# A graph layer and a mixture of experts on one core: eleven weight pairs in place of ten, unchecked places, three end signals

### What is the reference?

```python
x = x + gnn(layernorm(x), src, dst, edge_weight)     # below
x = x + ffn(layernorm(x))

# gnn
agg = segment_sum(edge_weight[:, None] * x[src], dst, 625)
h = batchnorm((agg + (1 + eps) * x) @ W1 + b1)       # 256 -> 256
h = batchnorm(h @ W2 + b2)

# ffn
topk_logits, topk_idx = top_k(x @ Wr + br, 2)        # of 64 experts
gates = softmax(topk_logits)
for e in range(64):                                  # 256 -> 512 -> 256
    y = relu(x @ W1[e] + b1[e]) @ W2[e] + b2[e]
    out += combine[:, e:e+1] * y
```

### Which lines change?

- The ring holds eleven pairs, and each pair has semaphores of its own. Nine pairs instead of eight have space of their own and are loaded at the start. The space comes from smaller regions, from `vec` and `brow` moved into a shared region, from `ocmp` in bfloat16, and from a descriptor space of 4096 bytes for GpSimd's DMAs.
- The places that TensorE reads per batch are no longer checked against their bounds at run time.
- TensorE's transpose of the vectors and its read of the flag `any_more` (VectorE's too) come before the last batch instead of after it.
- The combine of unit 15 comes before the wait for the last unit's weights instead of inside the last unit.
- The last combine signals after tiles 1, 3 and 4, and VectorE waits for each part.

```diff
-RING = 5
-OWN = 8
+PAIRS = 11
+OWN = 9
...
-            [([1, BLOCKS // 4, EXPERTS], FP32)]])
+            [([1, BLOCKS // 4, EXPERTS], BF16)]])
...
-            for c in range(RING, UNITS):
-
-                sp.wait_ge(s_g1, c - RING + 1)
-                for pair in (2 * c, 2 * c + 1):
+            for c in range(UNITS - PAIRS // 2):
+
+                pairs = [p for p in (2 * c + PAIRS, 2 * c + PAIRS + 1) if p < 2 * UNITS]
+                sp.wait_ge(s_g1, c + 1)
+                for pair in pairs:
                     load_w1(pair)
-                sp.wait_ge(s_g2, c - RING + 1)
-                for pair in (2 * c, 2 * c + 1):
+                sp.wait_ge(s_g2, c + 1)
+                for pair in pairs:
                     load_w2(pair)
...
             for b in range(3, BATCHES):
+                if b == BATCHES - 1:
+                    any_more = dve.value_load(flags[0:1, 1:2], min_val=0, max_val=1)
                 onehots(b, batch(b), b % 2)
-            any_more = dve.value_load(flags[0:1, 1:2], min_val=0, max_val=1)
...
-            dve.wait_ge(s_cb, MAIN)
             for n, (a, b) in enumerate(OUT_T):
+                dve.wait_ge(s_cb, MAIN + n)
...
-                _, places = nc.values_load_multi_w_load_instructions(offs[0:1, cols], engines=[mybir.EngineType.PE], min_val=0,
-                                                                     max_val=(LAST - 1) * 512 + STEP * NT)
+                _, places = nc.values_load_multi_w_load_instructions(
+                    offs[0:1, cols], engines=[mybir.EngineType.PE], min_val=0, max_val=(LAST - 1) * 512 + STEP * NT,
+                    skip_runtime_bounds_check_because="a place comes from a node number, which is clamped below NODES")
...
             for b in range(BATCHES):
+                if b == BATCHES - 1:
+                    pe.wait_ge(s_vec, 96)
+                    pe.wait_ge(s_xwc, NT)
+                    pe.transpose(ps[7][:, 0:NVEC], vec[:, :], idt[0:NVEC, 0:NVEC]).then_inc(s_vt, 1)
+                    any_more = pe.value_load(flags[0:1, 1:2], min_val=0, max_val=1)
                 add_batch(b, slice(b * BATCH, (b + 1) * BATCH), b % 2)
...
-            pe.wait_ge(s_vec, 96)
-            pe.wait_ge(s_xwc, NT)
-            pe.transpose(ps[7][:, 0:NVEC], vec[:, :], idt[0:NVEC, 0:NVEC]).then_inc(s_vt, 1)
-            any_more = pe.value_load(flags[0:1, 1:2], min_val=0, max_val=1)
...
+                    if last and t % 2:
+                        ins.then_inc(s_cb, 1)
                 if tiles[-1] == NT - 1:
                     ins.then_inc(s_cb, 1)
...
-                slot, par = c % RING, c % 2
-                pe.wait_ge(s_w1[slot], loads(c) if c < UNITS else loads(c) + 32)
+                par = c % 2
+                if c == UNITS:
+                    combine(c - 1, (c - 1) % 2)
+                for pair in (2 * c, 2 * c + 1):
+                    pe.wait_ge(s_w1[pair % PAIRS], loads(pair))
                 pe.wait_ge(s_xtc, c + 1)
-                hidden(par, slot)
-                if c >= 1:
+                hidden(c, par)
+                if 1 <= c < UNITS:
                     combine(c - 1, (c - 1) % 2, range(2))
...
-            combine(MAIN - 1, (MAIN - 1) % 2)
+            combine(MAIN - 1, (MAIN - 1) % 2, last=True)
...
-    nc = bacc.Bacc("TRN2", target_bir_lowering=False, num_devices=1)
+    nc = bacc.Bacc("TRN2", target_bir_lowering=False, num_devices=1, dynamic_dma_scratch_size=4096)
```

More of the change, by code:

```diff
@@ L114, in gnn_moe @@
         wrs = sb("wrs", [128, 2, EXPERTS])
-        brow = sb("brow", [1, EXPERTS])
         ones_f = sb("ones_f", [1, 128])
-        vec = sb("vec", [NVEC, 128])
         vecT = sb("vecT", [128, NVEC])
@@ L153, in gnn_moe @@
         oflag = sb("oflag", [1, OVER_UNITS], I32)
-        (AT,), (w1_8, ys, sel) = region("adjacency", NT * NODES + 75, [
+        (AT,), (w1_8, ys, sel) = region("adjacency", NT * NODES, [
             [([128, NT, NODES], FP32)],
@@ L162, in gnn_moe @@
             [([128, 2, 2 * HID], FP32), ([128, 2, 2, 128], FP32)]])
-        (Q,), (HIg,), (pick,) = region("windows", 2 * NODES + 30, [
+        (Q,), (HIg,), (pick,) = region("windows", 2 * NODES, [
             [([EP, 2, BATCH * COLS], BF16)],
@@ L168, in gnn_moe @@
             [([128, 2, NT, NP], FP32)]])
-        (identE, zero), (ocmp,) = region("windows_and_nodes", 10 * EXPERTS + 320, [
+        (identE, zero), (ocmp,) = region("windows_and_nodes", 384, [
             [([128, 128], FP32), ([128, 512], BF16)],
-            [([1, BLOCKS // 4, EXPERTS], FP32)]])
+            [([1, BLOCKS // 4, EXPERTS], BF16)]])
         (w1g, w2g, fb1s, EF, eC, eW), (w2_8,) = region("gnn_parameters", 8 * D, [
@@ L179, in gnn_moe @@
             [([128, 2, 4 * D], FP32)]])
-        (e_src, e_dst, e_f), (Sel, slm, LO, HI, HIt), (hr, hn, iota_t) = region("edge_rows", 2500, [
-            [([EROWS, EP], I32), ([EROWS, EP], I32), ([EROWS, 6, EP], FP32)],
+        (e_src, e_dst, e_f, vec, brow), (Sel, slm, LO, HI, HIt), (hr, hn, iota_t) = region("edge_rows", 2361, [
+            [([EROWS, EP], I32), ([EROWS, EP], I32), ([EROWS, 6, EP], FP32), ([NVEC, 128], FP32), ([1, EXPERTS], FP32)],
             [([NP, TOPK, NT, EXPERTS], FP32), ([NP, NT, EXPERTS], FP32),
@@ L206, in w2r, with w1e, w2e @@
             return w2o[:, pair, :, :] if pair < OWN else (w2_8, w2_9)[pair - OWN]
[L208 to L212, removed]
+        def w1e(c, h):
+            return w1r((2 * c + h // 2) % PAIRS)[:, h % 2, :]
+        def w2e(c, h):
+            return w2r((2 * c + h // 2) % PAIRS)[:, h % 2, :]
         x1 = xs
-        over_slot = MAIN % RING
-        os = w2r(2 * ((MAIN + 1) % RING)).rearrange("p a b -> p (a b)")[0:NP, 0:NT * D].rearrange("p (t d) -> p t d", t=NT)
+        over_xg = MAIN % XG
+        os = w2r((2 * MAIN + 2) % PAIRS).rearrange("p a b -> p (a b)")[0:NP, 0:NT * D].rearrange("p (t d) -> p t d", t=NT)
         banks = ctx.enter_context(nc.psum_tensor("banks", [128, 8 * 512], FP32))
@@ L278, in gnn_moe @@
         s_ovr = sem("overflow_table_ready")
-        s_w1 = [sem(f"w1_loaded{s}") for s in range(RING)]
-        s_w2 = [sem(f"w2_loaded{s}") for s in range(RING)]
+        s_w1 = [sem(f"w1_loaded{s}") for s in range(PAIRS)]
+        s_w2 = [sem(f"w2_loaded{s}") for s in range(PAIRS)]
         s_gp = sem("gate_parts_ready")
@@ L319, in back_rows, with loads @@
             return ps[(7 + t) % 8][0:NP, 0:D]
-        def loads(c):
-            return 32 * (c // RING + 1)
+        def loads(pair):
+            return 16 * (pair // PAIRS + 1 + (pair >= 2 * UNITS))
         OUT_T = [(0, 2), (2, 4), (4, NT)]
@@ L350, in load_w1 @@
             def load_w1(pair):
-                sp.dma_start(w1r(pair % (2 * RING)), f1[:, pair * 2:pair * 2 + 2, :]).then_inc(s_w1[pair // 2 % RING], 16)
+                sp.dma_start(w1r(pair % PAIRS), f1[:, pair * 2:pair * 2 + 2, :]).then_inc(s_w1[pair % PAIRS], 16)
             def load_w2(pair):
-                sp.dma_start(w2r(pair % (2 * RING)), f2[:, pair * 2:pair * 2 + 2, :]).then_inc(s_w2[pair // 2 % RING], 16)
+                sp.dma_start(w2r(pair % PAIRS), f2[:, pair * 2:pair * 2 + 2, :]).then_inc(s_w2[pair % PAIRS], 16)
             for c in range(OWN):
@@ L360, in _ @@
             sp.wait_ge(s_h, 4)
-            for c in range(OWN, 2 * RING):
+            for c in range(OWN, PAIRS):
                 load_w1(c)
@@ L371, in _, with load_over_w1, load_over_w2 @@
             load_w2(OWN + 1)
-            for c in range(RING, UNITS):
-                sp.wait_ge(s_g1, c - RING + 1)
-                for pair in (2 * c, 2 * c + 1):
+            for c in range(UNITS - PAIRS // 2):
+                pairs = [p for p in (2 * c + PAIRS, 2 * c + PAIRS + 1) if p < 2 * UNITS]
+                sp.wait_ge(s_g1, c + 1)
+                for pair in pairs:
                     load_w1(pair)
-                sp.wait_ge(s_g2, c - RING + 1)
-                for pair in (2 * c, 2 * c + 1):
+                sp.wait_ge(s_g2, c + 1)
+                for pair in pairs:
                     load_w2(pair)
[L382 to L386, removed]
+            def load_over_w1(e, c, h):
+                sp.dma_start(w1e(c, h), f1[:, bass.ds(e, 1), :].rearrange("p a f -> p (a f)")).then_inc(s_w1[(2 * c + h // 2) % PAIRS], 16)
+            def load_over_w2(e, c, h):
+                sp.dma_start(w2e(c, h), f2[:, bass.ds(e, 1), :].rearrange("p a f -> p (a f)")).then_inc(s_w2[(2 * c + h // 2) % PAIRS], 16)
             sp.wait_ge(s_ovr, 1)
             for load, freed in ((load_over_w1, s_g1), (load_over_w2, s_g2)):
-                sp.wait_ge(freed, UNITS - RING + 1)
+                sp.wait_ge(freed, (2 * UNITS + 1 - PAIRS) // 2 + 1)
                 for h in range(PER):
                     e = sp.value_load(oexp[0:1, h:h + 1], min_val=0, max_val=EXPERTS - 1)
-                    load(e, UNITS % RING, h)
+                    load(e, UNITS, h)
             any_over = sp.value_load(oflag[0:1, 1:2], min_val=0, max_val=1)
@@ L402, in _ @@
```

(41 more changed lines are left out.)

### What does the profiler show before the change?

How to read it: one execution, slowest core, us unless ns; L and a number is a source line. 1 busy time by engine, 2 the same in 40 slices (tenths; PEclk the granted TensorE clock), 3 DMA queues, 4 the chain that set the end, 5 groups by cost and what they waited for, 6 DMA issues and landing times.

```text
span 256.4 us, 4455 instructions
## 1 busy us (share of the span) xinstructions
PE 207.8 (81%) x1677; PEld 135.2 (53%) x1678; DVE 99.7 (39%) x292; ACT 43.0 (17%) x96; POOL 27.2 (11%) x58
## 2 busy tenths in 40 slices
PE   4633586859968897579999999999999959859881
PEld 1532455536758696425566655555666516425350
DVE  4985364141578268221244443233334302202112
ACT  2003021130231420010221121122212201021010
POOL 5000000000100000750222101222210000000000
PEclk9999998567999979977999999999999997997998
DMA  4999999900170240659999999999999999999903
GB/s 128 292 409 408 411 407 409 389 18 0 13 315 3 102 164 3 213 162 335 417 385 396 408 404 406 403 410 406 404 407 404 408 407 410 410 409 409 360 17 100
DMA packets 21594, 76.69 MB, mean 299 GB/s; under 512 B 2339, under 2 KB 3053, under 8 KB 21572
## 3 DMA queue, kind: packets, MB, share of 16 engines
q1 hardware_dynamic: 20304, 73.26, 73.5%
q0 software_dynamic: 816, 2.23, 2.8%
q10 hardware_dynamic: 452, 0.90, 1.1%
HBM read 75.08 MB, written 1.30 MB: 298 GB/s over the span
## 4 chain that ended last, share of the span: by engine, by line
PE 51%; DVE 16%; SPq 15%; DMA 8%; issue 6%; ACT 2%; DVEq 0%; POOLq 0%; ACTq 0%
PE banks L1235 10%; PE banks L1225 9%; PE banks L1206 8%; SPq L354 7%; SPq L351 6%; DMA w_ring<-in_L_ffn_W 6%; PE banks L1101 5%; PE banks L1045 5%; DVE onehot_sources L714 3%; PE banks L1213 2%; PE banks L1218 2%; PE banks L1058 2%; DVE onehot_sources L710 2%; DMA xn_or_hT<-xf_rows,idx 1%; PE banks L999 1%
## 5 line engine op out<-in xcount | busy, mean ns | idle before, releaser
L1235 PE MATMUL banks<-adjacency,windows 128*125 128x256 f32 x170 | 45.7, 402 | 0.7 <-ACT adjacency L584 0.7
L918 DVE COPY edge_rows<-banks 128x512 f32<-128x512 f32 x17 | 11.8, 692 | 82.2 <-PE banks L1206 82.2
L1235 PEld LDWEIGHTS banks<-adjacency,windows 128*125 128x125 f32 x170 | 30.4, 195 | 19.1 <-issue 15.9
L1206 PE MATMUL banks<-w_ring,onehot_sources 128*32 128x512 f32 x224 | 29.8, 653 | 7.1 <-DMA w_ring<-in_L_ffn_W 6.6
L1225 PE MATMUL banks<-w_ring,edge_rows 128*32 128x256 f32 x448 | 28.8, 400 | 0.7 <-ACT edge_rows L580 0.7
L470 POOL DMA_INDIRECT xn_or_hT<-xf_rows,idx x17 | 18.2, 1068 | 90.2 <-PE banks L1199 55.1
L1045 PE MATMUL banks<-onehot_sources 125*128 125x60 bf16 x240 | 13.2, 225 | 16.8 <-DVE onehot_sources L714 12.9
L580 ACT ACTIVATE edge_rows<-nT_xw 128x512 f32<-128x512 f32 x17 | 10.7, 632 | 77.3 <-DVE nT_xw L912 77.3
L1045 PEld LDWEIGHTS banks<-onehot_sources 125*128 125x128 bf16 x240 | 11.8, 119 | 19.8 <-issue 19.8
L1225 PEld LDWEIGHTS banks<-w_ring,edge_rows 128*32 128x32 f32 x448 | 13.9, 113 | 13.1 <-issue 6.1
L1206 PEld LDWEIGHTS banks<-w_ring,onehot_sources 128*32 128x32 f32 x224 | 7.2, 115 | 19.9 <-issue 10.1
(11 more groups left out here) (194 smaller groups left out, 219.6 us busy)
## 6 DMA issues: line engine op xcount, KB each, us to landing
w_ring<-in_L_ffn_W SPq DMA_DIRECT2D x52, 1024.0 KB, 18.5
w_ring<-in_L_ffn_W SPq DMA_DIRECT2D x8, 512.0 KB, 14.3
adjacency<-in_L_ffn_W SPq DMA_DIRECT2D x3, 1024.0 KB, 18.3
onehot_sources<-in_L_ffn_W SPq DMA_DIRECT2D x3, 1024.0 KB, 19.2
gnn_parameters<-in_L_ffn_W SPq DMA_DIRECT2D x3, 1024.0 KB, 17.9
nT_xw<-in_L_ffn_W SPq DMA_DIRECT2D x3, 1024.0 KB, 18.3
xf_rows<-xn_or_hT SPq DMA_DIRECT2D x1, 640.0 KB
xs<-in_x ACTq DMA_DIRECT2D x1, 560.0 KB
```

The costliest lines, as they stand in the source:

```text
L1206: ins = mm(ps[1][rows, 0:HID], xgT[:, par, k, rows], w1e(slot, h)[:, k * HID:(k + 1) * HID], start=(k == 0), stop=(k == 1))
L1235: ins = mm(total(t), pick[:, par, t, :], ys[:, par, :], start=(isinstance(c, int) and c == 0 and t % 2 == 0), stop=False, skip_group_check ...
```

### How fast was the old version?

| what | value |
|---|---|
| time, median of 3 runs | 260.81 us (259.98 to 260.86) |
| time of the profiled execution | 258.25 us |
| span of the profiled execution | 256.4 us |
| mean granted TensorE clock | 0.938 |
| TensorE matmul busy | 207.8 us (81%) |
| VectorE busy | 99.7 us (39%) |
| ScalarE busy | 43.0 us (17%) |
| GpSimd busy | 27.2 us (11%) |
| read from HBM | 75.08 MB |

### What happened to the run time?

The edit saved 8.8% of the run time.

The changed kernel takes 236.81 us (median of 4 runs, 236.19 to 238.79), against 260.39 us for the kernel before: a ratio of 0.9122, with a 95% interval of 0.9047 to 0.9198. The profiled execution of the changed kernel took 236.72 us; that of the kernel before, 258.25 us, was one of its faster ones, so the spans of the two traces differ by 21.4 us and the medians by 23.6.

A forecast was written before the change was run, and what follows sets the result against it. TensorE's sequencer was taken to bound the adjacency stage, weight loads the expert units. Gains of 6.3 (adjacency), 5.1 (ring), 0.6 and 1.0 us (end) made 13, of which 12 were kept: 249.0 us, range 244.0 to 254.0.

The forecast's parts named there:

- What bounds where: Whole kernel: TensorE's own sequencer paces the adjacency batches until about 53 us; weight loads at 409 GB/s bound from about 112 us.
- The checks: Before the first five adjacency batches: bounds checks estimated at 1.2 us of each 2.65 us gap, 6 us saved.
- The later batches: Next five adjacency batches: xw_product and a transpose already cover most of the gap; 0.3 us each, 1.5 us saved.
- The transpose and the flag read moved ahead of the last batch: End of the adjacency stage: the last batch must wait for ScalarE's copy, costing about 1.2 us net.
- The eleventh pair: Expert weight ring: 2.1 MB loaded while transfers are idle in the middle, 5.1 us less to load behind the restart.
- The combine ahead of the last unit: Last unit: unit 15's combine precedes the wait for the last weights, but copies it covered are exposed; 0.6 us saved.
- The three signals of the last combine: Kernel end: the sums can start after four of the ten matmuls instead of all, 1.0 us saved.
- The small descriptor space: GpSimd's gathers: it may hold them back, so only 12 of the 13 us gain is kept.
- The prediction's way to a slower time: Gathers: 4 KB holds less than one, so each of 17 waits for its predecessor; about 264 us, slower chance 0.04.

### Why was the prediction right in direction and too small?

**The main cause.** The kernel became 23.6 us faster (260.39 to 236.81 us), and 20 to 21 us of that come from one thing: TensorE's reads of the places are no longer checked. With the checks taken out of the old kernel and nothing else changed it took 240.04 us against 260.22, which is 20.2 us; with the checks put back into the new kernel it took 258.24 us, 21.4 more. The prediction gave the adjacency stage 6.3 us of gain, and it brought 16.6.

**What bounds where: right.** The prediction said that TensorE's sequencer, not VectorE, sets the pace of the ten adjacency batches, though the profile named VectorE as the releaser of most of the waits, and that weight loads at 409 GB/s bound the expert units. Both held. What the early stage won reached the units nearly whole: the adjacency closed 16.6 us earlier, and the first unit started 16.4 us earlier.

**The checks: the step that failed.** It estimated that the checks were 1.2 us of a 2.65 us gap, and said that no row splits it. The trace of the new kernel has 160 instructions fewer, 16 per batch, and the gap before batch 1 fell from 2.51 to 0.21 us; with only the checks taken out of the old kernel the count is the same 4295 and the gap 0.23 us, and with the checks put back into the new one they are 4455 and 2.50 us again. So the checks were 2.3 us of the gap, some 0.14 us an instruction. The Trainium skill ("Advanced Engine Details and Errata", Control Flow Timing) gives about 108 ns for a compare-and-branch. If the 16 are of that kind, which no run here shows, they would be 1.7 us by it, an estimate; the measured gap is larger, and decides. Batch 4 started 8.5 us earlier (30.61 to 22.07 us) where 6 were forecast. It is not five times 2.3 us because VectorE, which these batches did not wait for before, now binds two of them: the five gaps fell from 12.2 to 3.6 us in all, and 3.4 of what is left stand ahead of batches 2 and 3 of the new kernel, which start 0.13 us after VectorE's one-hot matrices are made (17.23 and 20.07 us):

```profile
17.36 1.40 PE L1046 MATMUL banks<-onehot_sources 125*128 125x60 bf16 x24 [1.98 <-DVE onehot_sources L713]
20.20 1.41 PE L1046 MATMUL banks<-onehot_sources 125*128 125x60 bf16 x24 [1.44 <-DVE onehot_sources L713]
```

**The later batches: the larger miss.** It said that in the batches with an xw_product (1.86 us) and a transpose the engine's own work already covers most of the gap, and counted 0.3 us each. The first such round of the kernel before, from batch 4 to batch 5, bears that out: 3.69 us of work, 0.36 us idle. The rounds behind it do not (same trace, idle time ahead in brackets; L1045 is the batch, L1058 the xw_product):

```profile
34.65 1.39 PE L1045 MATMUL banks<-onehot_sources 125*128 125x60 bf16 x24 [0.36 <-issue]
38.73 1.09 PE L1045 MATMUL banks<-onehot_sources 125*128 125x60 bf16 x24 [1.17 <-DVE onehot_sources L714]
39.66 1.11 PE L1058 MATMUL banks<-gnn_parameters,nT_xw 128*125 128x256 f32 x4
42.82 1.22 PE L1045 MATMUL banks<-onehot_sources 125*128 125x60 bf16 x24 [1.83 <-DVE onehot_sources L714]
43.86 2.05 PE L1058 MATMUL banks<-gnn_parameters,nT_xw 128*125 128x256 f32 x4
46.84 1.42 PE L1045 MATMUL banks<-onehot_sources 125*128 125x60 bf16 x24 [0.52 <-issue]
```

A round lasted 4.02 to 4.09 us whether its xw_product took 1.11 us or 2.05. So the checked reads set the pace of these rounds too: they run beside the engine's work, and the work was not what the round waited for. Without the checks a round is its work alone, 0.73, 1.13 and 0.23 us for batch, product and transpose. From batch 4 to batch 8 each took 2.25 us on average (22.07 to 31.05 us) in place of 4.06, so four of them gave 7.3 us and not 1.2. The remaining 0.8 us of the 16.6 lie between batch 8 and the end of the stage, where the last checks gone outweigh the moved flag read.

Why the matmuls are slower in some rounds than in others stays open. Stretches of the kernel before (us, busy time of the engines, granted clock, DMA share, GB/s):

```profile
32.00:33.90 1.90, 1.90 (x7) 1.41 (x6) 1.85 (x5) 0.00 (x0) 0.00 (x0) 1.00 1.03 410
39.70:40.60 0.90, 0.90 (x8) 0.75 (x6) 0.73 (x2) 0.00 (x0) 0.00 (x0) 1.00 0.98 391
44.00:46.00 2.00, 2.00 (x7) 1.45 (x6) 1.92 (x5) 0.00 (x0) 0.00 (x0) 0.50 1.03 412
```

At 44 us the granted clock is at its lower level (0.50, 1.2 GHz), which would explain 1.87 us for the four matmuls of an xw_product against 1.13 in the new kernel; at 32 us they took 1.86 us while the record says 1.00. So the recorded clock does not account for it all. The Trainium skill ("TensorE: Matmul & The Clock Gate", Part 1) has the array at 1.2 GHz when it has been idle and at 2.4 GHz when busy. The new kernel, which works through these rounds without gaps and has 1.13 us in four of five, agrees with that; but idle time alone does not decide it, for with the checks put back into the new kernel the xw_product took 1.11 us in three rounds, at a recorded 1.00, two of them with 1.8 us idle before the batch.

**The transpose and the flag read moved ahead of the last batch: right sign.** Forecast as a cost of 1.2 us, read from two traces as 1.6: from the end of the last xw_product to the closing matmul it is 3.37 us in the new kernel and 1.78 us in the old one without checks.

**The eleventh pair: right in kind, a little large.** 2.1 MB at 409 GB/s were to be 5.1 us. The new kernel with ten pairs took 242.09 us, 5.3 us more; that the two agree so closely is partly luck, since 1.6 us of it is a last result at a lower granted clock. The last unit itself started 3.6 us later, or 4.6 counted from the first reload.

**The combine ahead of the last unit: wrong sign.** It was to save 0.6 us, on the ground that TensorE waits for the last weights and has the time. It had not: in the kernel before, the wait was 1.13 us, and the copy and the combine take 2.9. Inside the last unit the combine had cost almost nothing: without it the unit's result starts 5.11 us after its hidden layer instead of 5.40, 0.3 us sooner, as the copies between the steps are then exposed.

```profile
237.28 1.93 PE L1225 MATMUL banks<-w_ring,edge_rows 128*32 128x256 f32 x32
240.34 1.06 PE L1206 MATMUL banks<-w_ring,onehot_sources 128*32 128x512 f32 x8 [1.13 <-DMA w_ring<-in_L_ffn_W]
```

With eleven pairs the last unit no longer has to wait for its weights at all. The new kernel with this combine put back inside the last unit took 233.94 us against 236.81, and its last unit started at 218.04 us, right behind unit 15's result, instead of 220.90. So this part of the change costs nearly 3 us.

**The three signals of the last combine: right, a little small.** Forecast 1.0 us; from the start of the last combine to the end it is 8.13 us before and 6.41 after, 1.7 us less. No run has them alone, but the old kernel without checks has 8.1 us there too, and the three variants of the new kernel 6.5 to 6.7.

**The small descriptor space: no harm.** 1 us was held back for it. The gathers' row of the page of before, and of after:

```profile
L470 POOL DMA_INDIRECT xn_or_hT<-xf_rows,idx x17 | 18.2, 1068 | 90.2 <-PE banks L1199 55.1
```

```profile
L469 POOL DMA_INDIRECT xn_or_hT<-xf_rows,idx x17 | 18.1, 1067 | 89.9 <-PE banks L1201 54.7
```

They issue in the same time, and wait for TensorE as before. The prediction's way to a slower time, 264 us because 4 KB hold back each gather, did not come about, and no run shows 4 KB to be too little for a gather.

### What carries over to other kernels?

When an engine idles ahead of a group whose operands have long been made, count the control instructions on its own stream: here 16 check instructions per batch were 2.3 us of every 4.06 us round, and one argument was worth 20.2 us. Before one round is taken for all, lay several side by side: rounds that last the same, 4.02 to 4.09 us here, while their own work takes from 2.3 to 3.7 us, are paced by something else, and what paces them is worth the difference. Before work is moved ahead of a wait, compare it with the length of that wait: 2.9 us of work ahead of 1.13 us of waiting lost nearly 3 us.

### What did the runs show of the hardware that was not expected?

- A checked read of eight places costs TensorE's sequencer 2.3 us more than an unchecked one, for 16 instructions.
- Four matmuls of 128 x 256 took 1.86 us in one round of a stage with gaps and 1.11 us in another, at a recorded granted clock of 1.00 in both; without the gaps they took 1.13 us.
- In the last unit the copies between TensorE's steps are exposed when the combine is moved out. The last result then took 3.61 and 3.54 us in two of the traced kernels, with the granted clock at 0.50 to 0.57, and 1.97 us at 1.00 in the third. What decides between the two is not shown.
